# Local attention with the probabilities as the stationary operand and the division behind the value products

**Trace summary.** The page is one execution under the profiler, slowest core; times in us unless marked ns, Lnnn a source line. Parts: engine busy times, 40 slices in busy tenths (PEclk is TensorE's granted clock), DMA queues, the critical chain, the costliest instruction groups (busy, mean ns, idle before and its releaser), DMA issues. The chain is left out here.

```text
span 8267.7 us, 195355 instructions
## 1 busy us (share of the span) xinstructions
PE 6813.9 (82%) x78857; PEld 4375.0 (53%) x79050; DVE 4478.5 (54%) x6888; ACT 3816.9 (46%) x7771; POOL 2039.5 (25%) x814
## 2 busy tenths in 40 slices
PE   8997997777788788888888887888788877779676
PEld 4555664555566466646655664666466534345333
DVE  4442114444666466656655664666466556444676
ACT  5553334333445444444454444444444556522455
POOL 2231001111344144324423441444144200000111
PEclk9998997776899999999999999999899988889888
DMA  0000000000100000100000000000000000000000
GB/s 26 0 0 21 0 0 4 0 0 0 32 19 21 23 19 20 27 15 19 20 24 19 19 20 22 20 21 19 23 20 19 14 4 0 5 16 0 8 0 10
DMA packets 64965, 113.31 MB, mean 14 GB/s; under 512 B 21816, under 2 KB 23360, under 8 KB 63304
## 3 DMA queue, kind: packets, MB, share of 16 engines
q1 hardware_dynamic: 64848, 111.60, 4.9%
HBM read 33.93 MB, written 2.10 MB: 4 GB/s over the span
## 5 line engine op out<-in xcount | busy, mean ns | idle before, releaser
L1636 POOL TENSOR_TENSOR ffn_m<-ffn_m 128x1024 f32<-128x1024 f32 x384 | 1078.7, 2809 | 2738.1 <-DVE ffn_m L1670 2738.1
L1320 PE MATMUL ffn_p_ps<-ffn_wa,ffn_xs 128*128 128x512 f32 x1536 | 772.1, 626 | 240.0 <-ACT ffn_xs L1506 137.6
L1668 DVE TENSOR_TENSOR ffn_m<-ffn_p_ps,ffn_tab 128x1024 f32<-128x1024 f32 x384 | 470.2, 1225 | 731.9 <-ACT ffn_sq L1512 731.9
L1384 PE MATMUL ffn_o_ps<-ffn_pt,ffn_va 64*64 64x32 f32 x15360 | 812.9, 229 | 0.0
L1519 ACT ACTIVATE ffn_lnr<-ffn_ss,ffn_tiny 128x16 f32<-128x16 f32 x384 | 118.1, 308 | 1427.9 <-DVE ffn_ss L1675 1427.9
L1384 PEld LDWEIGHTS ffn_o_ps<-ffn_pt,ffn_va 64*64 64x64 f32 x15360 | 709.3, 146 | 1.6
L1342 PE MATMUL ffn_g_ps<-ident,ffn_qr 128*128 128x128 f32 x3072 | 478.6, 290 | 189.7 <-ACT ffn_va L1539 186.6
L1384 PE MATMUL ffn_o_ps<-ffn_pt,ffn_vb 64*64 64x32 f32 x9216 | 629.5, 229 | 0.0
L433 ACT ACTIVATE attn_e<-attn_st_ps 128x512 f32<-128x512 f32 x768 | 416.8, 595 | 424.3 <-PE attn_st_ps L353 422.4
L1342 PEld LDWEIGHTS ffn_g_ps<-ident,ffn_qr 128*128 128x128 f32 x3072 | 356.3, 148 | 417.7 <-issue 297.0
L1641 POOL TENSOR_TENSOR ffn_e<-ffn_e,ffn_rden 128x1024 f32<-128x1024 f32 x192 | 525.2, 2735 | 129.5 <-DVE ffn_rden L1697 129.5
(11 more groups left out here) (267 smaller groups left out, 13178.6 us busy)
## 6 DMA issues: line engine op xcount, KB each, us to landing
ffn_vb<-ffn_va SPq DMA_DIRECT2D x1152, 64.0 KB, 2.0
ffn_wa<-f_wa SPq DMA_DIRECT2D x6, 2176.0 KB, 8.7
ffn_w<-f_w SPq DMA_DIRECT2D x3, 2048.0 KB
ffn_wm<-f_wm SPq DMA_DIRECT2D x6, 580.5 KB, 3.8
x_res<-x_t SPq DMA_DIRECT2D x1, 2048.0 KB
out_t<-x_res SPq DMA_DIRECT2D x1, 2048.0 KB
ffn_w<-f_w SPq DMA_DIRECT2D x1, 1024.0 KB
load_raw<-c_bf SPq DMA_DIRECT2D x1, 964.0 KB
```

What stands on the lines that cost most here:

```text
L1320: mm = pe.matmul(p_ps[:, b, :], xs[:, par * 128:par * 128 + 128], w_qk[:, 2 * kind + b, :], start=True, stop=True)
L1384: mm = pe.matmul(o_ps[rows(p), hp // 4, k * 128 + 32 * j:k * 128 + 32 * j + 32], block_of[j][rows(p), hp * DH:hp * DH + DH], pt[rows(p), h ...
L1636: pool.tensor_tensor(m1[:, kind, :], m1[:, kind, :], m2[:, kind, :], ALU.add).then_inc(sem["summed"], 1)
L1668: ve.tensor_tensor(heads(m1[:, kind, :]), both(p_ps), tb(0, 0, DH), ALU.mult)
```

**Starting point.**

| what | value |
|---|---|
| median of three runs | 8248.15 us |
| the profiled execution: its own time, its span | 8269.44 us, 8267.7 us |
| mean granted TensorE clock of the span, as a share of full speed | 0.904 |
| stretch 2050 to 6400 us, which holds nearly all of the stack: TensorE busy | 3684.60 of 4350 us, clock 0.93 |
| the same stretch: VectorE, ScalarE, GpSimd busy | 2638.93, 2075.14, 1549.50 us |
| distance of neighbouring tiles' last operation (the add at L1702), undisturbed clock | 18.44 and 20.17 us in turn |
| the same, mean of 13 tiles from 2403.24 to 2664.54 us | 20.1 us |

**Reference program.**

```python
q, k, v = split(x @ Wqkv)                      # 16 heads of 64
q = l2norm(q) * qs; k = l2norm(k) * ksc        # per head
q, k = rotary(q, scale), rotary(k, 1 / scale)
# windows of 32 queries; keys and values are the window before and the own one (64 tokens)
sim = einsum('bhwie,bhwje->bhwij', bq, bk2) * 8.0
sim = where(mask, -max, sim)
attn = softmax(sim, -1)
out = einsum('bhwij,bhwje->bhwie', attn, bv2)
return out.reshape(...) @ Wo
```

**Patch.** Values are projected with 128 tokens as the stationary operand in two matmuls (one for each half of the heads) in place of four with 64 tokens; the transfers of `vb` now also swap the halves of the tile. In the value products the turned, undivided probabilities (64x32) are the stationary operand and the values (64 columns) stream, so the product has tokens on the partitions. VectorE multiplies it by the inverse sums as it empties the two banks of `o_ps` (`divide`), TensorE turns the result (`turn_out`, eight transposes into `g_ps`), and ScalarE copies it for the output projection. The scaling of the queries moves from VectorE to GpSimd, in the place of the former division, with a small `cap_queries` on VectorE ahead of it. ScalarE shifts the next sequence before it empties the turned queries, no longer at the step's end.

```diff
+                    other = slice(64 - 64 * p, 128 - 64 * p)
                     if par:
-                        sp.dma_start(vb[a:b, 1, 0, :], va[b:c, 0, 1, :]).then_inc(done, 16)
-                        sp.dma_start(vb[b:c, 1, 0, :], va[a:b, 1, 0, :]).then_inc(done, 16)
-                    sp.dma_start(vb[a:b, par, 1, :], va[b:c, par, 0, :]).then_inc(done, 16)
-                    sp.dma_start(vb[b:c, par, 1, :], va[a:b, par, 1, :]).then_inc(done, 16)
+                        sp.dma_start(vb[64 * p:64 * p + 32, 1, 0, :], va[96:128, 0, p, :]).then_inc(done, 16)
+                        sp.dma_start(vb[64 * p + 32:64 * p + 64, 1, 0, :], va[0:32, 1, p, :]).then_inc(done, 16)
+                    sp.dma_start(vb[rows(p), par, 1, :], va[32:96, par, p, :]).then_inc(done, 16)
+                    sp.dma_start(vb[rows(p), par, 2, :], va[other, par, p, :]).then_inc(done, 16)
...
-                for c in range(2):
-                    guard(c)
-                    at = par * 128 + 64 * c
-                    for p in range(2):
-                        mm = pe.matmul(g_ps[rows(p), c, :], xs[:, at:at + 64], wv[:, 512 * p:512 * p + 512], start=True, stop=True)
-                    mm.then_inc(sem["v_done"], 1)
-
-            def turn(n, r):
+                for p in range(2):
+                    guard(p)
+                    pe.matmul(g_ps[:, p, :], xs[:, par * 128:par * 128 + 128], wv[:, 512 * p:512 * p + 512], start=True, stop=True).then_inc(sem["v_done"], 1)
...
-                    pe.wait_ge(sem["qr_ready"], START + n * 2 + r // 2 + 1)
+                    pe.wait_ge(sem["qr_ready" if r else "q_ready"], START + n + 1)
                 if r < 2:
                     pe.wait_ge(sem["v_kept"], START + n * 2 + r + 1)
+                elif prev:
+                    pe.wait_ge(sem["ot_kept"], START + n * 2 + r - 5)
...
+            def turn_out(n, turned):
+
+                pe.wait_ge(sem["on_ready"], START + n + 1)
+                for r in range(2):
+                    pe.wait_ge(sem["t_kept"], START + turned + r)
+                    for k in range(4):
+                        mm = pe.transpose(g_ps[:, r, k * 128:k * 128 + 128],
+                                          on[:, 4 * r + k, :, :].rearrange("q p c -> q (p c)"), ident[:, :])
+                    mm.then_inc(sem["ot_done"], 1)
...
-                pe.wait_ge(sem["p_ready"], START + n + 1)
+                pe.wait_ge(sem["e_ready"], START + n + 1)
...
-                block_of = (va[:, 0, 0, :], va[:, 0, 0, :], vb[:, 0, 1, :], va[:, 0, 1, :]) if par == 0 else \
-                    (vb[:, 1, 0, :], va[:, 1, 0, :], vb[:, 1, 1, :], va[:, 1, 1, :])
-                for phase in range(2):
-                    for k in range(4):
-                        for j in range(4):
-                            for p in (0, 1) if phase == 0 else (1, 0):
-                                hp = k + 4 * (phase ^ p)
-                                mm = pe.matmul(o_ps[rows(p), hp // 4, k * 128 + 32 * j:k * 128 + 32 * j + 32],
-                                               block_of[j][rows(p), hp * DH:hp * DH + DH], pt[rows(p), hp, 32 * j:32 * j + 32],
-                                               start=True, stop=True)
+                chunk = lambda c, p: va[:, par, p, :] if c == p else vb[:, par, 2, :]
+                block_of = lambda j, p: vb[:, par, j // 2, :] if j == 2 or (j == 0 and par) else chunk(j // 2, p)
+                for hp in range(NB):
+                    for j in range(4):
+                        for p in range(2):
+                            mm = pe.matmul(o_ps[32 * j:32 * j + 32, p, hp * DH:hp * DH + DH], pt[rows(p), hp, 32 * j:32 * j + 32],
+                                           block_of(j, p)[rows(p), hp * DH:hp * DH + DH], start=True, stop=True)
                 mm.then_inc(sem["pv_done"], 1)
...
+                    turn(n + 1, 0, prev)
+                    turn(n + 1, 1, prev)
                 if prev:
+                    turn_out(n - 1, n * 4 + 5 if nxt else n * 4 + 3)
                     out_proj(n - 1, (0, 1, 2, 3))
                 if nxt:
-                    turn(n + 1, 2)
+                    turn(n + 1, 2, prev)
                 if prev:
                     out_proj(n - 1, (4, 5, 6, 7))
                 if nxt:
-                    turn(n + 1, 3)
+                    turn(n + 1, 3, prev)
...
             def keep_out(n):
                 for r in range(2):
-                    act.wait_ge(sem["pv_done"], START + n + 1)
+                    act.wait_ge(sem["ot_done"], START + n * 2 + r + 1)
                     act.wait_ge(sem["out_y"], START + n)
-                    act.activation(ot[:, 4 * r:4 * r + 4, :].rearrange("p i t -> p (i t)"), o_ps[:, r, :], ACT.Copy).then_inc(sem["ot_kept"], 1)
+                    act.activation(ot[:, 4 * r:4 * r + 4, :].rearrange("p i t -> p (i t)"), g_ps[:, r, :], ACT.Copy).then_inc(sem["ot_kept"], 1)
...
+                if next_sequence is not None:
+                    shift_sequence(next_sequence)
+                if nxt:
+                    keep_turned(n + 1, 1 - par, (0, 1))
                 if prev:
                     keep_out(n - 1)
                 if nxt:
-                    keep_turned(n + 1, 1 - par, range(4))
-                if next_sequence is not None:
-                    shift_sequence(next_sequence)
+                    keep_turned(n + 1, 1 - par, (2, 3))
...
-            def normalise(n, par):
-                pool.wait_ge(sem["rden_ready"], START + n + 1)
-                probs = e[:, par, :, :, :].rearrange("q i p c -> q (i p) c")
-                pool.tensor_tensor(probs, probs, rden[:, :].unsqueeze(2).to_broadcast([128, HEADS, DH]), ALU.mult).then_inc(sem["p_ready"], 1)
...
+            def scale_queries(n):
+                pool.wait_ge(sem["summed"], START + n * 2 + 1)
+                pool.wait_ge(sem["rn_capped"], START + n + 1)
+                pool.wait_ge(sem["t_done"], START + n * 4)
+                pool.tensor_tensor(heads(qr[:, 0, :]), heads(m1[:, 0, :]), rn[:, 0, :].unsqueeze(2).to_broadcast([128, HEADS, DH]), ALU.mult).then_inc(sem["q_ready"], 1)
+
+            with pool.Fori(0, DEPTH * NTS) as n:
+                add_rotated(n, 0)
+                scale_queries(n)
+                add_rotated(n, 1)
...
-            def scale_rows(n, kind):
-                ve.wait_ge(sem["summed"], START + n * 2 + kind + 1)
-                ve.wait_ge(sem["rn_ready"], START + n * 2 + kind + 1)
+            def cap_queries(n):
+                ve.wait_ge(sem["rn_ready"], START + n * 2 + 1)
+                ve.tensor_scalar(rn[:, 0, :], rn[:, 0, :], 8e12, None, ALU.min).then_inc(sem["rn_capped"], 1)
+
+            def scale_keys(n):
+                ve.wait_ge(sem["summed"], START + n * 2 + 2)
+                ve.wait_ge(sem["rn_ready"], START + n * 2 + 2)
                 ve.wait_ge(sem["t_done"], START + n * 4)
-                ve.scalar_tensor_tensor(heads(qr[:, kind, :]), rn[:, kind, :].unsqueeze(2).to_broadcast([128, HEADS, DH]),
-                                        1e12 if kind else 8e12, heads(m1[:, kind, :]), ALU.min, ALU.mult).then_inc(sem["qr_ready"], 1)
+                ve.scalar_tensor_tensor(heads(qr[:, 1, :]), rn[:, 1, :].unsqueeze(2).to_broadcast([128, HEADS, DH]),
+                                        1e12, heads(m1[:, 1, :]), ALU.min, ALU.mult).then_inc(sem["qr_ready"], 1)
 
...
+            def divide(n, par):
+                ve.wait_ge(sem["pv_done"], START + n + 1)
+                ve.wait_ge(sem["rden_ready"], START + n + 1)
+                ve.wait_ge(sem["ot_done"], START + n * 2)
+                ve.tensor_tensor(on[:, :, :, :].rearrange("q i p c -> q p i c"), o_ps[:, :, :].rearrange("q p (i c) -> q p i c", c=DH),
+                                 rden[:, par, :, :].rearrange("q i p -> q p i").unsqueeze(3).to_broadcast([128, 2, NB, DH]),
+                                 ALU.mult).then_inc(sem["on_ready"], 1)
...
                 soften(n)
                 if nxt:
+                    cap_queries(n + 1)
                     rotate(n + 1, 1 - par, 1)
-                    scale_rows(n + 1, 0)
+                if prev:
+                    divide(n - 1, 1 - par)
+                if nxt:
                     square_sums(n + 1, 1)
                 invert(n, par)
                 if nxt:
-                    scale_rows(n + 1, 1)
+                    scale_keys(n + 1)
                 if prev:
```

More of the change, by code:

```diff
@@ L1247, in local_stage @@
         qt, kt = s.sb("qt", [128, NB, 128]), s.sb("kt", [128, NB, SEQ])
-        top, den, rden = (s.sb(n, [128, HEADS]) for n in ("top", "den", "rden"))
+        top, den = s.sb("top", [128, HEADS]), s.sb("den", [128, HEADS])
+        rden = s.sb("rden", [128, 2, NB, 2])
         sim, e = s.sb("sim", [128, 1024]), s.sb("e", [128, 2, NB, 2, DH])
         pt, ot = s.sb("pt", [128, NB, 128]), s.sb("ot", [128, NB, 128])
-        va, vb = s.sb("va", [128, 2, 2, 512]), s.sb("vb", [128, 2, 2, 512])
+        on = s.sb("on", [128, NB, 2, DH])
```

(57 more changed lines are left out.)

**Predicted.** The prediction took a loop that no engine fills, the turn's start set by VectorE's chain; 8248 + 200 (step pairs) + 30 (layers' start and end) - 50 (half clock) gave about 8430 us, within 8290 to 8540 us.

**After the run.** Run time went up by 3.9%.

The kernel after takes 8577.92 us (median of four runs, 8576.25 to 8581.75), the kernel before 8252.67 us on the same chip; the ratio is 1.0392, with a 95% interval of 1.0374 to 1.041. It is 325 us slower, outside the predicted range of 8290 to 8540 us.

A forecast was written before the change was run, and what follows sets the result against it.

The forecast's parts named there:

- The value products' gain does not reach the end: Value products ahead of TensorE's wait for the values' copies: 2.4 us saved a step only lengthens that wait.
- The tail's growth: From the queries' turn to the next projection: transposes, bank pauses and the moved shift add 2.1 us per pair, 200 us.
- The clock: Half-clock stretches cost about 0.8 us a step before; with more slack mid-step perhaps 50 us in all come back.
- The layers' ends: Start and end of each layer: they become longer, adding about 30 us in all.

**Why the prediction was right in direction and wrong in size.**

**The main cause.** What the change saves lies ahead of a fixed wait, and what it adds lies behind it. The value products are 2.4 us shorter a step, but TensorE then waits for the copies of the values, which VectorE's square sums hold up by way of ScalarE's order; the saved time became a longer pause of TensorE, 3.43 us in the step in place of 1.04. Behind the pause come the new transposes, and they run at half the clock. Two numbers make up nearly all of the 325 us. At the full clock the step grew from 19.3 to 20.45 us, which is 221 us in 192 steps. The half clock cost 0.85 us a step before and 1.32 after, some 90 us more; about 10 us are the layers' ends. The 20.45 us were measured with three spare matmuls a step in the pause and nothing else changed: that took the kernel from 8577.92 to 8321.38 us, so the half clock costs the kernel after 257 us in all, where the kernel before pays about 160 us (0.85 us in 192 steps).

With the spare matmuls kept, leaving out the turning of the product, its passes through the banks and its copy's place behind the turned queries took the kernel on to 8050.51 us, so these are worth 271 us. The step was then 18.99 us, against 19.3 us for the kernel before at the full clock: the rest of the change gains only some 60 us. That kernel beat the kernel before by 220 us (8270.97 us beside it), but the other 160 us of this are the half clock that the kernel before pays and this one does not.

**The value products' gain does not reach the end: right.** The prediction said that the 2.4 us only lengthen the wait. They did, from 1.04 to 3.43 us in the step, and the turn of the queries started 14.8 us into the step before and after. The kernel before with half of its value products left out, and none of the change, showed the same and more: it took 8320.41 us, slower than the 8266.47 us beside it.

**The tail's growth: right.** Predicted were 2.1 us for a pair of steps, from eight more transposes, the pauses between bank copies, and the shift of the sequence moved forward, so about 20.35 us a step at the full clock (19.3 and 1.05). With the clock held up by the spare matmuls the step was 20.45 us. How the sum is made up was seen less well: leaving out the transposes alone, with ScalarE's order as it was, made the kernel slower still (8773.8 us): in the step read, TensorE then waited 1.81 us for the copy of the product, and the clock stayed at 0.50 for 6 us.

**The clock: wrong, and this is the step that failed.** The prediction said that half-clock stretches cost about 0.8 us a step before and that "with more slack in the middle perhaps 50 us of it come back". It took the stretches as given, so that some would fall into the new slack. But a longer pause brings the low clock with it, and onto the work right behind it: behind all 192 waits for the copied values the clock fell to between 0.50 and 0.67, where before it stayed at 1.00 behind 132 of 144, and with the pause filled it was 0.97 over the stack in place of 0.88. Before, the step was 20.15 us against 19.3 without the low clock, a loss of 0.85 us; after, it was 21.77 against 20.45, a loss of 1.32 us. So the term is not 50 us back but some 90 us lost (0.47 us, 192 times), and that difference of 140 us is nearly all of the miss from 8430 to 8578 us. The Trainium skill's page "TensorE: Matmul & The Clock Gate", section "Why this matters for your kernels", warns of idle pauses between bursts of matmuls, for the clock then goes back to the half rate. The trace of the kernel after agrees: behind a pause of 3.43 us, with the turn at 2635.28 us, the granted clock read 0.50 from about 2635.5 to 2638.5 us. With 90 us lost in place of 50 us won, the prediction's sum gives 8570 us.

**The layers' ends: near enough.** 30 us were set down; the time between a layer's last tile and the next one's first stayed at 158 to 160 us, and the last three steps of a layer took 45.9 us instead of 39.4, of which 1.6 us a layer are not in the steps' growth: some 10 us in all.

**The way out that the prediction did not see.** It named the order on ScalarE, but took the wait as VectorE's and so as fixed. It was ScalarE's order: the copies of the values had their input, and stood in the list behind norms whose input was not there. With the copies of the values and of the turned queries ahead of the norms, and the change otherwise as it was, the step was 18.02 us and the kernel took 7913.7 us, 4.2% faster than before. The kernel before was not run with such an order; it had a pause of 1.04 us at the same place, so a part of this gain may have been open to it without the change.

**What to carry to other kernels.**

Before pricing a saving on an engine that runs in order, look for the next wait on it and follow who ends that wait, by way of which queue: a saving ahead of a fixed wait is a pause, and work added behind it costs in full. A pause of TensorE is not neutral, as what follows it may run at half the clock; three spare matmuls a step won 257 us here. When an engine waits for a copy, see what stands ahead of the copy in the other engine's list: here, moving the copies of the values and of the turned queries past two operations of 0.31 us won 664 us, more than all else.

**What the runs showed of the hardware.**

Less work can take longer: with half of the value products left out of the kernel before, the pause grew to 2.9 us and the kernel lost 54 us. The pause's length alone did not decide when the clock fell. Behind the waits of up to 1.05 us in the kernel before it stayed at 1.00 (132 of 132); behind those of 2.88 and 2.89 us in the shortened kernel it fell in 130 of 180; behind those of 3.43 us in the kernel after it fell each time. In the kernel before the clock also fell in the middle of the value products, with TensorE at work (0.66 from 3032 to 3035, then 0.50 to 3038); no run here shows why.

GpSimd's operations became shorter though VectorE's busy time over the stack was about the same (2638.93 us before, 2666.78 after): the adds took 2.81 us in the mean before and 2.35 after. In the step read before, the add that ran beside VectorE's scaling of the queries (a scalar_tensor_tensor) took 3.27 us and the other 2.35; in the step read after, no add runs beside such an operation, and both take 2.35. Over the whole run other engines waited for these adds 6.6 us before and 8.7 us after, so this is no part of the 325 us.
